# The experts' blocks as straight programs in place of loops

## The edit

The loops go. Every engine's 39 steps are written out, with t a number known when the program is built, so that waits on semaphores are on constants. Expert numbers are read 22 steps at a time on TensorE (21 numbers at the start, 19 at block 20) and 12 at a time on ScalarE (11 at the start, 13 at blocks 10 and 22, 5 at block 34) and VectorE (10, 12, 12 and 5).

```diff
+        def straight(step, eng, first, ahead=None, most=NBLK):
+
+            t = first
+            while t < NBLK:
+                n = min(most, NBLK - t)
+                known = None if ahead is None else experts(eng, t, n + ahead)
+                for k in range(n):
+                    step(t + k, (t + k) % 4, *([] if ahead is None else [known[k:]]))
+                t += n
...
-            blocks(lambda t, slot: load_block(t + 4, slot) if not isinstance(t, int) or t + 4 < NBLK else None, sp, -4)
+            straight(lambda t, slot: load_block(t + 4, slot) if t + 4 < NBLK else None, sp, -4)
...
-            blocks(add_block, pool, 0)
+            straight(add_block, pool, 0)
...
-            blocks(step, act, -2, 1)
+            straight(step, act, -2, 1, 12)
...
-            blocks(step, dve, -2, 0)
+            straight(step, dve, -2, 0, 12)
...
-            blocks(step, pe, -2, 1, 8)
+            straight(step, pe, -2, 1, 22)
```

## What the kernel has to compute

```python
x = x + xattn(layernorm(x), ctx_1024, Wq, bq, Wkv, bkv, Wo, bo)
y = layernorm(x)
gate = softmax(y @ Wg + bg)
w, chosen = top_k(gate, 2)            # w normalised to a sum of 1
for e in range(8):
    h = gelu(y @ W1[e] + b1[e])       # 256 -> 1024
    out += (h @ W2[e] + b2[e]) * w_of_e
x = x + out
```

## Baseline

| what | value |
|---|---|
| time, median of 3 runs | 479.41 us (478.26 to 480.38) |
| profiled execution, its own time | 479.1 us |
| its span in the profile | 476.4 us |
| instructions | 16113 |
| TensorE matmuls (PE) busy | 411.7 us, 86% |
| VectorE (DVE), ScalarE (ACT), GpSimd (POOL) busy | 314.1, 241.7, 196.7 us |
| first transposes of the experts' stage | 224.71 us |
| PE busy in 260 to 280 us, clock granted to TensorE | 20.00 of 20 us, 1.00 |
| PE busy in 240 to 260 us, clock granted to TensorE | 17.83 of 20 us, 0.91 |
| DMA queues that bring instructions | 49 packets, 0.64 MB |

### Profiler output for the unedited kernel

How to read it: one execution, slowest core, us unless ns; L and a number is a source line. 1 busy time by engine, 2 the same in 40 slices (tenths; PEclk the granted TensorE clock), 3 DMA queues, 4 the chain that set the end, 5 groups by cost and what they waited for, 6 DMA issues and landing times.

```text
span 476.4 us, 16113 instructions
## 1 busy us (share of the span) xinstructions
PE 411.7 (86%) x5037; PEld 321.7 (68%) x5038; DVE 314.1 (66%) x849; ACT 241.7 (51%) x625; POOL 196.7 (41%) x337
## 2 busy tenths in 40 slices
PE   5878898999999999931989999899989997999980
PEld 4656666666777777720867777688758876887760
DVE  6677899999988766454463666466646664666661
ACT  2337677777776556531543454345434453544430
POOL 3202488888777646683022222133212331223231
PEclk9989899999999999975898999899989998999996
DMA  7577677677776542534121331122313221322210
GB/s 262 109 193 231 196 258 216 208 196 220 220 200 205 161 111 73 162 118 147 43 50 25 48 49 35 33 44 37 45 27 56 40 44 26 51 49 29 24 14 0
DMA packets 53977, 50.70 MB, mean 106 GB/s; under 512 B 24353, under 2 KB 47905, under 8 KB 53793
## 3 DMA queue, kind: packets, MB, share of 16 engines
q1 hardware_dynamic: 46152, 41.06, 30.1%
q0 software_dynamic: 7152, 8.47, 10.5%
q10 hardware_dynamic: 624, 0.54, 0.3%
HBM read 33.73 MB, written 17.50 MB: 108 GB/s over the span
## 4 chain that ended last, share of the span: by engine, by line
PE 44%; issue 3%; DMA 3%; DVE 2%; POOL 1%; SPq 0%; ACT 0%; POOLq 0%; DVEq 0%; ACTq 0%
PE ps L1074 43%; PE ps L1310 2%; DMA out<-o,row_id 1%; DMA out<-xn,row_id 1%; DMA xlist<-rows,pos 1%; DMA area<-xlist 0%; POOL out L620 0%; DVE area L1032 0%; DVE xn L1049 0%; POOL xlist L589 0%; ACT area L775 0%; DVE o L1052 0%; DVE area L1030 0%; DVE xn L1052 0%; DVE o L1049 0%
## 5 line engine op out<-in xcount | busy, mean ns | idle before, releaser
L1074 PE MATMUL ps<-area,wts 128*128 128x128 f16 (+1 forms) x2896 | 197.6, 243 | 0.0
L1074 PEld LDWEIGHTS ps<-area,wts 128*128 (+1 forms) x2896 | 158.5, 103 | 41.2 <-issue 2.9
L1074 PE MATMUL ps<-wts,area 128*128 x624 | 154.8, 332 | 1.9 <-DVE area L1032 1.6
L775 ACT ACTIVATE area<-ps,late 128x128 f32<-128x128 f32 x312 | 89.2, 368 | 115.8 <-PE ps L1074 114.5
L1030 DVE TENSOR_SCALAR area<-area 128x512 f16<-128x512 f32 x78 | 33.0, 423 | 79.1 <-ACT area L775 79.0
L1074 PE MATMUL ps<-area 128*128 128x128 f16 (+3 forms) x832 | 66.5, 233 | 4.4 <-DMA area<-qd 2.0
L620 POOL DMA_INDIRECT out<-o,row_id x20 | 31.4, 1572 | 93.6 <-issue 64.4
L620 POOL DMA_INDIRECT out<-xn,row_id x19 | 30.1, 1587 | 94.1 <-issue 81.4
L1074 PEld LDWEIGHTS ps<-area 128*128 128x128 f16 (+1 forms) x832 | 51.0, 102 | 14.5 <-issue 6.4
L646 ACT ACTIVATE area<-ps 128x512 f32<-128x512 f32 x80 | 47.3, 595 | 24.1 <-PE ps L1074 22.3
L872 DVE TENSOR_REDUCE mx<-ps 128x3 f32<-128x462 f32 (+1 forms) x96 | 53.2, 576 | 6.9 <-PE ps L1074 6.6
(11 more groups left out here) (124 smaller groups left out, 432.0 us busy)
## 6 DMA issues: line engine op xcount, KB each, us to landing
stage<-in_w SPq DMA_DIRECT2D x32, 512.0 KB, 4.3
area<-xlist SPq DMA_DIRECT2D x39, 130.0 KB, 2.1
area<-qd SPq DMA_DIRECT2D x16, 256.0 KB, 3.6
qd<-wts SPq DMA_DIRECT2D x48, 64.0 KB, 3.1
area<-in_x SPq DMA_DIRECT2D x16, 128.0 KB, 4.6
out<-area SPq DMA_DIRECT2D x16, 128.0 KB
xlist<-pad_rows SPq DMA_DIRECT2D x11, 130.0 KB, 2.7
area<-in_b SPq DMA_DIRECT2D x1, 1024.0 KB, 6.9
```

What stands on the lines that cost most here:

```text
L775: last = nc.scalar.activation(h32[par][:, c * P:(c + 1) * P], h_ps[par][m][:, f * P:(f + 1) * P], ACT.Gelu_apprx_tanh, bias=b1T[:, ds(e * ...
L1074: return nc.tensor.matmul(out_, lhsT, rhs, start=start, stop=stop, skip_group_check=skip)
```

## A guess before measuring

TensorE was taken to bound the experts' stage from 225 us on. Terms: -16.8 + 5.3 + 1.6 + 0.9 + 1.0 = -8.0, so 471.4 us, 8 times in 10 between 466.5 and 476.0.

## Measured

Run time went down by 3.0%.

The changed kernel takes 463.93 us (median of 4 runs, 462.94 to 464.45), the kernel before 478.84 us beside it; the ratio is 0.9699 (95% interval 0.9636 to 0.9761). The change is faster by 14.9 us, almost twice the forecast 8.0. Only one execution of each kernel has a trace, and that of the kernel before took 479.1 us, in the upper half of its 474.83 to 480.38 us.

A forecast was written before the change was run, and what follows sets the result against it.

The forecast's parts named there:

- TensorE sets the pace, and the boundaries break it: From 225 us on TensorE sets the pace; five gaps (10.2 us) and four slow blocks (6.6) at group starts cost 16.8.
- The remaining read: At block 20 TensorE reads 19 numbers: 5.3 us at 0.30 a number, plus one slow block of 1.6.
- The slow block behind a gap: The block after a long TensorE gap takes 6.92 us against 5.28, 1.64 more, four times 6.6.
- The start, 0.9 us later: At the stage's start TensorE reads 21 numbers, not 4, and is free at 225.7 us, against first transposes at 224.71.
- ScalarE and VectorE, 1.0 us: Longer reads on ScalarE (13 numbers, about 2.2 us) and VectorE's split cost 0.5 us each.
- The rival, written-out code that has to be brought in for every block and makes TensorE wait: A 0.85 us gap in every second of 32 once-looped blocks adds 13.6 us, 485 us; chance of over 0.5% slower 0.07.

## Looking back

### Why the prediction was wrong

The main cause of the result: TensorE, which sets the pace of the experts' stage, stood still at five group boundaries while its sequencer read expert numbers into registers, and ran slowly after four of them. The change leaves one boundary, and its read happens to begin at a place where reads are cheap. With TensorE's program alone written out, the kernel took 462.84 us against 476.06, the whole gain; with the row of numbers moved by one place, so that the remaining read is dear, the changed kernel took 467.87 us against 474.9. That is a gain of 7.0 us, close to the 8.0 forecast; about half of the gain is luck, since neither the change nor the forecast took account of where in the row a read begins. The direction and the place of the gain were forecast; the time, 463.93 us, is below the stated range of 466.5 to 476.0, mainly because the one remaining read was sized at 5.0 us too much.

- **TensorE sets the pace, and the boundaries break it: right.** The price was somewhat low. 16.8 us was forecast for the five breaks. A period is the time from one block's transposes to the next block's; in the profile of the kernel before, the ten periods that hold the breaks last 74.53 us, where ten even ones of 5.556 us would last 55.56, so 19.0.
- **The remaining read, the step that failed.** The forecast drew a price of 0.30 us a number from the gaps ahead of four and of nine numbers, put the gap ahead of the remaining 19 at 5.3 us, and added a slow block of 1.6 behind it. The gap was 1.45 us, no slow block followed, and the two periods that hold it cost 13.17 - 2 x 5.63 = 1.9 us in place of 6.9. These 5.0 us are most of the distance between the forecast 8.0 and the measured 14.9. The line through reads of four and nine numbers was not wrong for such reads: with the row moved by one number the same 19 took 4.52 us (0.24 us a number) and left a gap of 4.12 us, with a slow block of 6.37 us behind it. What it missed is the place: the read at block 20 begins at a multiple of four numbers (16 bytes), and the five reads behind the gaps that the price was drawn from began at blocks 3, 11, 19, 27 and 35, none of them a multiple of four. Away from the stage's start, reads from multiples of four numbers took 0.34 us for 4, 0.54 for 5 (ScalarE), 0.86 for 9, 1.33 for 11, 1.74 for 15 and 1.85 for 19. That looks like four numbers in about 0.3 us and those left over at the end singly; this is a fit, and how the read is done inside is not shown.
- **The slow block behind a gap: right for the kernel before, but not every gap has one.** There the four gaps of 2.17 to 2.44 us were each followed by one. The first took 6.92 us for the block's matmuls, at a granted clock of 0.53 in the 2 us from 250 us on and 0.62 in the 2 us behind, so for part of the time at the lower of the clock's two levels. The Trainium skill's page "TensorE: Matmul & The Clock Gate" (section "HAM oscillation — how this bites in real kernels") tells of the same pattern, waits between groups of matmuls that make the next group start at the slow clock; these four gaps agree. With nine numbers read without a loop, gaps of 1.7 to 2.0 us were followed by blocks at 1.00 (5.66 us of matmuls in one); in that trace the slow blocks went together with some 0.5 us of each gap. But the length of the gap alone does not settle it: with 13 numbers read at once at block 3, a gap of 2.78 us was followed by a block at full pace, 0.54 + 5.12 us at 1.00, and later in the same run one of 3.01 us by a slow block. What else decides stays open.
- **The start, 0.9 us later: not so.** 21 numbers in place of 4 were to hold the first transposes up. Also read from a multiple of four, they took 2.46 us and were there before the first rows: the transposes came at 224.94 us against 224.71, and waited for the rows. With the row moved by one place the read took 5.82 us, the rows were there first, and the transposes came at 225.40, behind the read: the mechanism was sound, the price was not.
- **ScalarE and VectorE, 1.0 us: nothing.** Longer reads on these two engines were to hold TensorE up; the 1.0 was put down without a measurement. The reads were even longer than forecast (13 in 2.8 us, where 2.2 was assumed; 12 in 2.8 on VectorE), but TensorE's waits for VectorE stayed at 1.7 us, against 1.6. There is slack enough.
- **Not foreseen: the even blocks.** The 24 periods away from the breaks in both kernels were 5.556 us long on average before; the even ones of the changed kernel are 5.631. Over the 34 periods behind the stage's start that is 2.6 us lost. Periods of 5.50 us stand in the traces almost only in the two to five blocks behind a slow one or behind the stage's start; with the loop kept and the row moved by one place there is no slow block, and the even ones take 5.60 from the loop's second pass on. So the slow blocks seem to have given a little of their cost back. What runs ahead meanwhile is not settled.
- **The rival, written-out code that has to be brought in for every block and makes TensorE wait: not seen as gaps.** The instruction queues moved 0.98 MB in place of 0.64, but the only "issue" wait of TensorE after the start is that of the read. Whether bringing in code has a share in the longer even blocks is not shown.

Sum by measured terms, from the two profiled executions: -19.0 for the breaks, + 1.9 for the remaining one, + 0.2 for the start, + 0 for ScalarE and VectorE, + 2.6 for the even blocks = -14.3. The spans of these two executions differ by 14.4 us (476.4 and 462.0), the medians by 14.9.

The alternative that the runs turned up: the kernel before with its loops kept and the row of numbers moved by one place, a change of two expressions, took 468.87 us against 474.9, some 6 of the 15 us. Writing the code out at unchanged group sizes gave 3.0 us.

### What to carry to other kernels

An engine's read of run-time values into its registers is work on that engine's path: look for its record in the trace, and lay the values out so that each read begins at a multiple of 16 bytes, counted as here from the start of the tile; that was worth 1.3 us for nine numbers and 2.7 for nineteen. A price per item taken from two rows holds for items like those: before it is carried to four times the count, ask what else differs. Gaps on TensorE are to be priced with the block behind them, and a gap that gets shorter may save that block too.

### What the runs showed of the hardware

- Reads from SBUF into registers: 0.235 us a number on TensorE from places that are no multiple of four int32 (9 in 2.18 us, 17 in 4.05, 19 in 4.52), about as much on ScalarE and VectorE (13 and 12 in 2.8); from multiples of four 0.86 us for 9 and 1.85 for 19. A constant and a register's address cost about the same (17 at a constant address 4.04 us, 17 in a loop 4.05 and 4.36). The Trainium skill's page "SBUF — State Buffer" (section "Specifications (TRN2)") says that SBUF's cachelines are of 16 bytes and that going over to a new line costs; the step of 16 bytes agrees, but whether the line is the reason no run here shows.
- The first reads of the stage, when TensorE, ScalarE and VectorE began to read within some 0.1 us of each other, cost more than the same reads later: on TensorE four numbers took 0.91 us from place 0 against 0.34 from place 36, and 1.87 from place 1 against 1.01 from place 35. Whether it is the reading at once that costs, no run separates.
- The Trainium skill's page "DMA: Bandwidth & Descriptors" (section "Latency and other measured facts") puts the floor of such a load at some 600 ns. Here TensorE read four numbers in 0.34 us; the measurement decides.
- A backward branch of TensorE over a loop body of 8 steps took 0.22 to 0.24 us, over one of 16 steps 3.66 us, and the kernel with the longer body was slower than the one before by 1.6% (483.18 us against 476.06). The body of 8 steps ran its first pass at up to 5.81 us a block and later passes, with the cheap reads, at 5.60. Both could come from code that is at hand in the short loop and not in the long one; that was not tried by itself, and written-out code, of which every block is run for the first time, took only 5.63.
